# A norm spread over three engines, later waits for rotary loads, and pad issues split between two queues

## What was changed

The norm: two sequences are normed by VectorE, in place, and fourteen by ScalarE as a scale and an offset, also in place; the additions to X are done by VectorE for eleven sequences and by GpSimd for five. The rotary attention: the wait for all five loads moves on GpSimd to the first bias addition and on VectorE to the first product, and is gone on TensorE, which now waits for the laid-out weights at the projections only. The expert layers: four of the eight pad blocks are issued by ScalarE, which loads their four addresses itself.

```diff
--- before.py
+++ after.py
@@ -585,9 +585,9 @@
                             sp.dma_start(rows[E * ROOM + n * P:E * ROOM + (n + 1) * P, :], pad_row[:, E + n, :]).then_inc(sg["padded"], 16)
                 sp.wait_ge(sg["padded"], 16 * (E - 1))
                 sp.wait_ge(sg["pad_at_done"], 1)
-                _, pads = nc.values_load_multi_w_load_instructions(pad_at[0:1, :], engines=[mybir.EngineType.SP], min_val=0, max_val=(E - 1) * ROOM + TOKENS,
+                _, pads = nc.values_load_multi_w_load_instructions(pad_at[0:1, 0:E // 2], engines=[mybir.EngineType.SP], min_val=0, max_val=(E - 1) * ROOM + TOKENS,
                                                                    skip_runtime_bounds_check_because=in_range)
-                for e in range(E):
+                for e in range(E // 2):
                     sp.dma_start(rows[bass.ds(pads[e], P), :], pad_row[:, e, :]).then_inc(sg["padded"], 16)
                 sp.wait_ge(sg["padded"], 16 * (2 * E - 1))
                 sp.wait_ge(sg["sent"], 16 * T)
@@ -792,6 +792,12 @@
                         q = (s - SLOT) // QG
                         act_e.wait_ge(sg["top_done"], q + 1)
                         nc.scalar.activation(quarter(alpha, q), quarter(top, q), ACT.Sigmoid).then_inc(sg["alpha_done"], 1)
+                act_e.wait_ge(sg["padded"], 16 * (E - 1))
+                act_e.wait_ge(sg["pad_at_done"], 1)
+                _, pads = nc.values_load_multi_w_load_instructions(pad_at[0:1, E // 2:E], engines=[mybir.EngineType.Activation], min_val=0,
+                                                                   max_val=(E - 1) * ROOM + TOKENS, skip_runtime_bounds_check_because=in_range)
+                for e in range(E // 2, E):
+                    act_e.dma_start(rows[bass.ds(pads[e - E // 2], P), :], pad_row[:, e, :]).then_inc(sg["padded"], 16)
                 for s in range(NBLK + 2):
                     if s < NBLK:
                         i = s
@@ -2303,8 +2309,11 @@
 
 
         mv, sq, tot, msq = sb("mv", [P, NB, 2]), sb("sq", [P, NB, 2]), sb("tot", [P, NB, 2]), sb("msq", [P, NB])
-        rs, half, yn = sb("rs", [P, NB]), sb("half", [P, NB]), sb("yn", [P, 2, 4 * D])
-        dv, pw, nd, ad, nd2 = sem("dv"), sem("pw"), sem("nd"), sem("ad"), sem("nd2")
+        rs, half, offset = sb("rs", [P, NB]), sb("half", [P, NB]), sb("offset", [P, NB])
+        dv, pw, halves, offset_done, normed_dve, normed_act, added_dve, added_pool = (
+            sem(n) for n in ("dv", "pw", "halves", "offset_done", "normed_dve", "normed_act", "added_dve", "added_pool"))
+        OWN, BY_POOL = 2, (3, 5, 8, 10, 13)
+        four = lambda m, b: m[:, 4 * b:4 * b + 4, :].rearrange("p t d -> p (t d)")
         with nc.Block() as block:
             @block.vector
             def _(dve):
@@ -2329,17 +2338,22 @@
                 done(nc.vector.tensor_scalar(msq[:], msq[:], EPS, None, ALU.add))
                 dve.wait_ge(pw, 2)
 
-                def add(b):
-                    x = X[:, 4 * b:4 * b + 4, :].rearrange("p t d -> p (t d)")
-                    dve.wait_ge(nd, b + 1)
-                    nc.vector.tensor_tensor(x, x, yn[:, b % 2, :], ALU.add).then_inc(ad, 1)
+                nc.vector.scalar_tensor_tensor(offset[:], tot[:, :, 0], -1.0, rs[:], ALU.mult, ALU.mult).then_inc(offset_done, 1)
+                for b in range(OWN):
+                    nc.vector.tensor_scalar(four(xn, b), four(xn, b), tot[:, b, 0:1], rs[:, b:b + 1], ALU.subtract, ALU.mult).then_inc(normed_dve, 1)
                 for b in range(NB):
-                    y = xn[:, 4 * b:4 * b + 4, :].rearrange("p t d -> p (t d)")
-                    wait(dve, ad, b - 1)
-                    nc.vector.tensor_scalar(yn[:, b % 2, :], y, tot[:, b, 0:1], rs[:, b:b + 1], ALU.subtract, ALU.mult).then_inc(nd, 1)
-                    if b >= 1:
-                        add(b - 1)
-                add(NB - 1)
+                    if b < OWN:
+                        dve.wait_ge(normed_dve, b + 1)
+                    else:
+                        dve.wait_ge(normed_act, b - OWN + 1)
+                    if b not in BY_POOL:
+                        nc.vector.tensor_tensor(four(X, b), four(X, b), four(xn, b), ALU.add).then_inc(added_dve, 1)
+
+            @block.scalar
+            def _(act):
+                act.wait_ge(offset_done, 1)
+                for b in range(OWN, NB):
+                    nc.scalar.activation(four(xn, b), four(xn, b), ACT.Identity, bias=offset[:, b:b + 1], scale=rs[:, b:b + 1]).then_inc(normed_act, 1)
 
             @block.tensor
             def _(pe):
@@ -2348,10 +2362,13 @@
 
             @block.gpsimd
             def _(pool):
-                nc.gpsimd.memset(half[:], -0.5).then_inc(nd2, 1)
+                nc.gpsimd.memset(half[:], -0.5).then_inc(halves, 1)
                 pool.wait_ge(dv, NB + 7)
-                pool.wait_ge(nd2, 1)
+                pool.wait_ge(halves, 1)
                 nc.gpsimd.tensor_tensor(rs[:], msq[:], half[:], ALU.pow).then_inc(pw, 1)
+                for b in BY_POOL:
+                    pool.wait_ge(normed_act, b - OWN + 1)
+                    nc.gpsimd.tensor_tensor(four(X, b), four(X, b), four(xn, b), ALU.add).then_inc(added_pool, 1)
 
 
 def rope_attention(core, name, Wq, Wk, Wv, Wo, bo, cos_in, sin_in):
@@ -2464,7 +2481,6 @@
                 pool.wait_ge(prep, 1)
                 nc.gpsimd.affine_select(out=mask[:], in_=mask[:], compare_op=ALU.is_ge, fill=MASKED, base=0,
                                         pattern=[[-1, P]], channel_multiplier=1).then_inc(prep, 1)
-                pool.wait_ge(loaded, 80)
 
                 def body(j, t, s, front, score, value, out, batch):
                     if front is not None and j in (2, 4):
@@ -2489,15 +2505,15 @@
                         nc.gpsimd.tensor_tensor(rs[:], var[:], core.minus_half[:, 0:TC], ALU.pow).then_inc(sg["rs_done"], 1)
                     if batch is not None and j == 7:
                         pool.wait_ge(sg["x_normed"], TC * (batch + 1))
+                        if batch == 0:
+                            pool.wait_ge(loaded, 80)
                         xb = X[:, batch * TC:(batch + 1) * TC, :]
                         nc.gpsimd.tensor_tensor(xb, xb, bias[:].unsqueeze(1).broadcast_to([P, TC, D]), ALU.add).then_inc(sg["x_biased"], 1)
                 slots(body)
 
             @block.tensor
             def _(pe):
-                pe.wait_ge(w_ready, 4)
                 pe.wait_ge(prep, 2)
-                pe.wait_ge(loaded, 80)
 
                 def turn(i, n):
                     f = FILLS * n + i
@@ -2513,6 +2529,7 @@
                     if j < 4:
                         if j == 0:
                             pe.wait_ge(sg["xT_ready"], b + 1)
+                            pe.wait_ge(w_ready, 4)
                             wait(pe, sg["v_ready"], 2 * k)
                             wait(pe, sg["added"], k - OUT)
                         else:
@@ -2643,7 +2660,6 @@
 
             @block.vector
             def _(dve):
-                dve.wait_ge(loaded, 80)
 
                 def minima(t, n):
                     dve.wait_ge(sg["s_in"], visit(n, t) + 1)
@@ -2662,6 +2678,8 @@
                         minima(t, score)
                     if front is not None and j < 4:
                         o = j // 2
+                        if front == 0 and j == 0:
+                            dve.wait_ge(loaded, 80)
                         dve.wait_ge(sg["qk_in"], 4 * front + j + 1)
                         wait(dve, sg["rotated"], 4 * (front - 1) + 2 * (o + 1))
                         first, second = (prod[:, o, 0, :], prod[:, o, 2, :]) if j % 2 == 0 else (prod[:, o, 3, :], prod[:, o, 1, :])
```

## What the kernel has to compute

```python
def chunk_attention(x, Wq, Wk, Wv):        # the kernel adds the result to x
    ...                                    # out: softmax attention in 8 dimensions per head
    y = out + x
    mu = jnp.mean(y, axis=(1, 2), keepdims=True)      # one mean per sequence
    var = jnp.var(y, axis=(1, 2), keepdims=True)
    return (y - mu) / jnp.sqrt(var + EPS)

def rotary_attention(x, Wq, Wk, Wv, Wo, bo):   # on the normed rows of x
    q, k, v = heads(x @ Wq), heads(x @ Wk), heads(x @ Wv)
    q, k = apply_rope(q), apply_rope(k)        # multiplies by cos and sin of the position
    attn = softmax(causal(q @ k.T * scale))
    return (attn @ v) @ Wo + bo

def expert_ffn(x, centroids, ...):         # each token goes to the best of 8 experts
    expert = jnp.argmax(feats @ centroids.T, axis=1)
    ...
```

## Baseline

| | before |
|---|---|
| time, median of 3 runs | 4286.51 us (4281.28 to 4290.34) |
| profiled execution, own time | 4284.84 us |
| its span in the trace | 4283.1 us |
| TensorE busy | 3657.6 us, 85% |
| VectorE busy | 2761.8 us, 64% |
| ScalarE busy | 2241.2 us, 52% |
| GpSimd busy | 1941.8 us, 45% |

### One profiled run, no edit

One profiled execution on the slowest core, in us unless ns is written; L12 is line 12 of the kernel. 1 busy time (PEld: TensorE's weight loads), 2 busy tenths in 40 slices (PEclk: granted clock), 3 DMA queues, 4 the chain that ended last, 5 costly groups with the idle time before them and its releaser, 6 DMA issues. The chain is left out here.

```text
span 4283.1 us, 89508 instructions
## 1 busy us (share of the span) xinstructions
PE 3657.6 (85%) x31167; PEld 2189.0 (51%) x31167; DVE 2761.8 (64%) x6182; ACT 2241.2 (52%) x5440; POOL 1941.8 (45%) x1927
## 2 busy tenths in 40 slices
PE   5999999965959999999999999997766776797868
PEld 1333333324935555555555555556764665575546
DVE  6888888845446666666666666655455665465465
ACT  2666676742425555555555555553326553475367
POOL 2222222127426666656665666556541121466075
PEclk9999999975969999999999999995888998797979
DMA  5333334312642111111111111112452222110000
GB/s 97 57 57 58 59 58 61 49 35 67 203 130 50 40 42 44 45 41 40 45 44 42 40 42 44 45 31 74 159 171 56 66 69 51 34 60 7 1 1 40
DMA packets 418239, 252.25 MB, mean 59 GB/s; under 512 B 251186, under 2 KB 344354, under 8 KB 416642
## 3 DMA queue, kind: packets, MB, share of 16 engines
q1 hardware_dynamic: 409156, 228.56, 23.2%
q0 software_dynamic: 8640, 17.97, 1.3%
HBM read 75.12 MB, written 41.75 MB: 27 GB/s over the span
## 5 line engine op out<-in xcount | busy, mean ns | idle before, releaser
L2484 POOL TENSOR_TENSOR ra_prob<-ra_prob,ra_inverse 128x256 f32<-128x256 f32 (+3 forms) x512 | 639.8, 1254 | 636.6 <-DVE ra_inverse L2678 492.4
L2640 ACT ACTIVATE ra_prob<-ra_ps_s,ra_low 128x128 f32<-128x128 f32 (+3 forms) x1024 | 533.1, 529 | 741.6 <-DVE ra_low L2652 741.4
L2300 DVE TENSOR_REDUCE ca_mx<-ca_ps_s 128x2 f32<-128x1024 f32 x512 | 600.3, 1210 | 112.7 <-PE ca_ps_s L2161 112.3
L2226 ACT ACTIVATE ca_pT<-ca_ps_p 128x512 f32<-128x512 f32 x1024 | 547.7, 601 | 220.5 <-PE ca_ps_p L2171 218.6
L2652 DVE TENSOR_REDUCE ra_low<-ra_ps_s 128x2 f32<-128x256 f32 (+3 forms) x512 | 407.7, 817 | 310.8 <-PE ra_ps_s L2566 309.7
L2161 PE MATMUL ca_ps_s<-ca_kst,ca_qst 128*128 128x512 bf16 x1024 | 391.9, 388 | 41.7 <-DVE ca_mx L2300 24.5
L2508 PE MATMUL ra_ps_t<-ident,ra_prob 128*128 128x128 f32 x2560 | 364.4, 281 | 43.9 <-ACT ra_probT L2618 36.1
L2171 PE MATMUL ca_ps_p<-ca_qst,ca_kst 128*128 128x512 bf16 x1024 | 386.2, 382 | 4.0 <-ACT ca_pT L2226 3.9
L2508 PEld LDWEIGHTS ra_ps_t<-ident,ra_prob 128*128 128x128 f32 x2560 | 273.5, 141 | 213.2 <-ACT ra_probT L2618 83.3
L2566 PE MATMUL ra_ps_s<-ra_kz,ra_qz 64*128 64x128 f32 (+3 forms) x2048 | 381.0, 470 | 0.0
L2580 PE MATMUL ra_ps_o<-ra_probT,ra_v 128*64 128x512 f32 (+3 forms) x2048 | 331.7, 445 | 0.0
(11 more groups left out here) (411 smaller groups left out, 7270.8 us busy)
## 6 DMA issues: line engine op xcount, KB each, us to landing
moe_w_own<-moe_w1T SPq DMA_DIRECT2D x142, 256.0 KB
ra_qz<-ra_rot SPq DMA_DIRECT2D x512, 64.0 KB, 2.0
ra_kz<-ra_rot SPq DMA_DIRECT2D x512, 64.0 KB, 2.0
ca_kst<-ca_bounce SPq DMA_DIRECT2D x256, 64.0 KB
ca_bounce<-ca_thirds SPq DMA_DIRECT2D x192, 64.0 KB, 3.0
ca_qst<-ca_bounce SPq DMA_DIRECT2D x64, 192.0 KB
moe_hs<-moe_rows SPq DMA_DIRECT2D x142, 66.0 KB
moe_raw<-in_L_ffn_W SPq DMA_DIRECT2D x32, 256.0 KB, 2.9
```

The source lines that it names most:

```text
L2226: nc.scalar.activation(pT[:, (NS * hp + u) % PRING, :], ps_p[n % NP][:], ACT.Exp).then_inc(sg["drained"], 1)
L2300: nc.vector.tensor_reduce(mx[:, hm % 2, 2 * j:2 * j + 2], ps_s[m % 2][:].rearrange("p (b k) -> p b k", b=2), AX.X, ALU.max)\
L2484: nc.gpsimd.tensor_tensor(at, at, inverse[:, n % PROB, 2 * tile:2 * tile + 2].unsqueeze(2).broadcast_to([P, 2, keys]), ALU.mult)\
L2640: nc.scalar.activation(prob[:, score % PROB, t, head, 0:keys], part(score, t)[:, head, :], ACT.Exp, bias=low[:, score % PROB, at:at + 1], ...
```

## A guess before measuring

In each changed stretch a chain, not an engine's busy share, was taken to set the end. The sum was 4286.5 - 9.7 (norm) - 8.1 (rotary) = 4268.7 us, say 4269 us, with nothing for the pads; range 4260 to 4280 us.

## Timing with the edit

New time over old: 0.9987, so close to no change.

The changed kernel took 4279.7 us (median of 20 executions, 4275.08 to 4288.81) against 4286.64 us before (20 executions, 4276.68 to 4290.77). The ratio is 0.9987 with a 95% interval of 0.9981 to 0.9993, that is 5.6 us faster (3.0 to 8.1). The forecast was 17.8 us (9.7 and 8.1). The profiled execution took 4276.81 us and its span is 4275.1 us, 8.0 us under that of before.

What follows compares the result with a forecast made beforehand.

Steps and rivals of the forecast that it cites:

- rotary start: Start of the rotary attention: without early waits the first product comes at about 1247.8 us, not 1255.91; gain 8.1 us.
- the norm's term: Norm stretch: ScalarE's chain of fourteen norms, offset and last add takes 9.0 us against VectorE's 18.7 us; gain 9.7 us.
- the term of the later stages: Stages after the changed stretches: no term in the sum, which subtracts only 9.7 and 8.1 us from 4286.5 us.
- The pads: Expert layers' routing: the first row load is held by the scatter, so halving SyncE's eight pad issues gains nothing.
- The feared loss of 30 us by the clock: Shifted stages meet one more 107 us slice at 7, not 9 tenths clock: about 4299 us; slower by over 0.2%: 0.04.

## Looking back

### Why the prediction was right in its direction and too large

The changed kernel is faster because two chains at stage boundaries got shorter: the norm behind the chunk attention by 5.7 us (22.8 to 17.1 us) and the start of the rotary attention by 8.2 us (18.3 to 10.1 us). The norm shows this in all six traces that share its additions with GpSimd, within 0.1 us; the rotary start took 9.9 to 10.4 us in six traces and 11.6 us in the seventh. The forecast had 9.7 and 8.1 us, 17.8 us in all, and the time fell by 5.6 us (3.0 to 8.1), under a third of it: 0.13%, where the forecast gave a chance of 0.86 to more than 0.2%. That 4279.7 us still lies inside the forecast range of 4260 to 4280 us is owed to the width of the range. Two steps failed: the size of the norm's term, and the term of the later stages, which the sum put at nothing without a reason.

*The norm was mis-sized by 4.0 us.* The step said that fourteen norms on ScalarE take 8.1 us and that the last addition then adds 0.65 us. It failed twice.

- ScalarE took 9.98 us, 1.9 us more. The price, 0.575 us each (2.30 / 4), came from a pass over 128x512 that copies with a constant scale. The norm takes its scale and its offset from a tile, one value for each partition. Each took 0.80 us and they followed each other every 0.706 us ((9.98 - 0.80) / 13), on average 0.71 us each (9.98 / 14). The trace of before held nearer prices, by source (min/median/max ns), with one such operand and with two:

```profile
L769 ACT ACTIVATE moe_w1T<-moe_w1T,moe_cgb x16: 708/710/711, 944.6 to 3001.7; 128x512 f32<-128x512 f32 x16
...
L475 ACT ACTIVATE ffn_gn<-ffn_g,ffn_shift,ffn_rs x128: 814/835/835, 3695.3 to 4266.8; 128x512 f32<-128x512 f32 x128
```

  The Trainium skill, in "ScalarE: Activation LUTs", section "What ACT_TABLE_LOAD costs", says that each operand with one value for each partition adds about 93 ns to an activation and that neighbours overlap by as much; by its figures an estimate is 799 ns for one and 706 ns from one to the next, and the trace agrees (798 and 706 ns).
- The tail behind ScalarE was 2.87 us for 0.65 us, 2.2 us more. The forecast named this ("less if GpSimd and VectorE hinder each other") and gave it no price. While both added, each began one addition every 1.67 us: VectorE's took up to 1.75 us for 0.69 us, GpSimd's 1.71 us (the first 2.81 us) for the 1.27 us of a bias addition of the same size in the trace of before, at 1251.97 us, while VectorE was idle. That makes 0.84 us an addition for the two together, against 0.62 us for VectorE alone (9.92 / 16). With GpSimd's additions taken away VectorE ended 0.73 us behind ScalarE, near the forecast 0.65 us, and the stretch was 15.0 us, so the loss was shown, not only argued. The Trainium skill, in "SBUF — State Buffer", section "Who interferes with whom", says that a VectorE instruction with two inputs in SBUF contends with a GpSimd instruction that reads SBUF; the run without GpSimd's additions agrees.

*The rotary start was right*, with some luck in the last tenths: the step said that the statistics would run while the loads are under way and that the first product would come 10.1 us into the stage, when the projection is done, at about the time when the loads have landed. It came 10.1 us in, but ended by the last load. The projection was done 9.7 us in, as ScalarE had the raw weights 0.3 us sooner than before (4.8 for 5.1 us into the stage), and the load took 0.4 us more. So this start is set by when the loads land: in the trace without GpSimd's additions in the norm the projection was done 9.6 us in, and the load held the product until 11.6 us. VectorE's idle time of 11.51 us, which the step took to begin with the stage, began 1.5 us ahead of it (1236.13 and 1237.64 us); the sum went by the stage's start, so nothing came of it. The way of the gain through the stage was right: the remaining 1642 us of the rotary attention are the same within 0.3 us in the profiled pair, and within 1.2 us over all traces.

*The pads were right*: the step said that halving SyncE's share gains nothing, since the scatter ends later. The routing stays at 134.3 us, with the pads issued by 1044.5 us and the scatter's last issue at 1056.70 us; the pads alone measured 1.0002 (0.9994 to 1.0011), and with and without them the change took 4276.4 and 4275.5 us side by side.

*The sum failed at its silent step*, that the other stages keep their length to the microsecond. In the profiled pair the two expert loops were 1.1 and 4.2 us longer, the gated slots 2.6 us, a ternary layer 1.6 us; the state space layer with the last ternary layer was 2.4 us and the chunk attention 1.1 us shorter: 5.9 us of 13.9 were not seen in the span. No run gave these 5.9 us to a part of the change. In the kernel without the pads the gated slots took 454.6 and 454.3 us in two executions, with them 461.4 and 461.6 us, but with the pads alone 455.0 us, and the last two layers went the other way (440.7 and 441.3 against 435.5 and 438.6 us). The chunk attention up to its norm, which runs ahead of all that was changed, took 908.7 to 913.9 us over all traces. The same changed kernel was 5.6 us faster (3.0 to 8.1) in the first comparison and 13.7 us (8.6 to 18.9) in another. So 13.9 us is what the two stretches gave. That the rest of the difference between the comparisons lies in the other stages is inferred, as only the profiled executions show stages, and the comparisons did not all run on one chip. What sets the length of these stages, where the instructions are the same, is open: no run isolated it. TensorE's granted clock is a candidate and not settled: of six executions of the changed kernel the fastest (4267.6 us) had 0.921 and the slowest (4280.93 us) 0.911, but the gated slots took 454.3 and 462.4 us in two traces at the same 0.87. The feared loss of 30 us by the clock did not come; the clock of the span is 0.915 for 0.916.

### What to carry to other kernels

Take the price of an instruction from a row with the same kinds of operands: a scale and an offset read from a tile cost ScalarE 0.71 us for each 128x512 block where a constant scale cost 0.575 us. Before work is shared between VectorE and GpSimd, see whether both would read their inputs from SBUF at once: here five additions on GpSimd made the norm 2.1 us longer than VectorE alone. A gain of 0.3% is read from the stretch that it acts in, which here repeated to half a microsecond but for one late load, and not from the whole, where other stages move by several. In a sum of small gains, ask how far the stages that are put at nothing move between executions.

### What the runs showed of the hardware

VectorE and GpSimd, adding from SBUF at once, each began one addition every 1.67 us, in turn. Without the other, VectorE began one every 0.62 us, and GpSimd took 1.27 us for a bias addition of the same size. The gated slots, with 7717 matrix products in each trace, took 454 to 463 us, and the length was the same within 0.3 us in two executions of one kernel, both for the whole change and for the change without the pads; other stages of the same two kernels differed by up to 3.1 us between their executions.
